# Feed-forward buffers laid over attention's, and the first gate/up pairs moved into attention's last slots

### Which function is being tuned?

```python
def attn(x, Wq, Wk, Wv, Wfc):              # x: (4, 8192, 1024)
    Q = (x @ Wq.T).reshape(b, s, 16, 64)   # K and V alike
    scores = jnp.einsum('bshd,bstd->bsht', Q, K) / math.sqrt(64)
    out = jnp.einsum('bsht,bstd->bshd', softmax(scores), V).reshape(b, s, 1024)
    return out @ Wfc.T

def ffn(x, w_gate, w_up, w_down):          # hidden 3072, weights / 127
    gate = jnp.einsum('bsd,hd->bsh', x, wg)
    up = jnp.einsum('bsd,hd->bsh', x, wu)
    return jnp.einsum('bsh,dh->bsd', silu(gate) * up, wd)

x = x + attn(layernorm(x), ...)
x = x + ffn(layernorm(x), ...)
```

### What does the change do?

All of attention's large SBUF tensors become column ranges of one tensor, `arena`, and the feed-forward's tensors are other views of the same ranges, each taken over when its last user is done (`a_pair`, `a_down`, `hT`, `x2T`, `xy`). The PSUM banks are shared in the same way: gate uses the Q/K banks, up uses the V bank and the bank of the transposes, down uses the banks of scores, output and values. The barrier is gone; single semaphore waits stand at each takeover. The transposed load of the first stripe and three pairs of weights are issued in slot 100, the other weights from slot 120 on. One gate/up pair of the first stripe stands behind PE's attention work in each of the slots 120 to 133, with its silu and product one slot later. For the first seven pairs silu(g) is computed as g/2 (1 + tanh(g/2)): ACT makes the tanh and DVE needs two products of 128x512 in place of one. From pair 7 on, ACT computes Silu as before.

```diff
--- before.py
+++ after.py
+TAIL = 120
+N_TAIL = 14
+N_TANH = 7
...
-        s_phase = sem("s_phase")
-
-        def barrier():
-            with nc.Block() as blk:
-                def meet(e):
-                    e.nop().then_inc(s_phase, 1)
-                    e.wait_ge(s_phase, 5)
-                blk.sync(meet)
-                blk.gpsimd(meet)
-                blk.tensor(meet)
-                blk.scalar(meet)
-                blk.vector(meet)
...
+            arena = sb("arena", [128, 101120], BF16)
+            top_col = [0]
+
+            def place(n):
+                col = top_col[0]
+                top_col[0] += n
+                return col
+
+            def half(col, n, rows=128):
+                return arena[0:rows, col:col + n]
+
+            def full(col, n):
+                return arena[0:128, col:col + 2 * n].bitcast(F32)
...
+            a_pair = ([a_stg + 4096 + 2048 * i for i in range(3)]
+                      + [a_w + 2048 * i for i in range(12)]
+                      + [a_xnT, a_xnT + 2048, a_xn, a_vn]
+                      + [a_qb, a_qb + 2048, a_kb, a_kb + 2048]
+                      + [a_xt + 2048 * 8])
+            wg = [half(col, 1024) for col in a_pair]
+            wu = [half(col + 1024, 1024) for col in a_pair]
+            a_down = ([a_qb + 4096 + 1024 * i for i in range(4)]
+                      + [a_kb + 4096 + 1024 * i for i in range(4)]
+                      + [a_vg + 1024 * i for i in range(4)]
+                      + [a_ee + 1024 * i for i in range(4)]
+                      + [a_wf + 1024 * i for i in range(8)])
+            wd = [half(col, 1024) for col in a_down]
+            hT = half(a_xt + 2048 * 2, 24 * 512)
+            x2T = [half(a_stg, 4096), half(a_xn2, 4096)]
+            xy = [xt[9], xt[0], xt[1], sb("xy3", [128, 1024], F32)[:]]
+            th = xy[3][:, 0:512]
+            sg = [sb(f"sg{i}", [128, 512], BF16) for i in range(2)]
...
+            pTf = e_(nc.psum_tensor("pT", [128, 512], F32))
+            pT = pTf[:, :].bitcast(BF16)
+            pG = pQ
+            pU = [pV, pTf]
+            pD = [pS[0], pS[1], pO, pP]
...
+                    def load_x2(s):
+                        if s == 0:
+                            sy.wait_ge(s_x2s[0], 32)
+                            sy.wait_ge(s_x2s[1], 32)
+                        if s >= 2:
+                            sy.wait_ge(s_u, 24 * (s - 1))
+                            sy.wait_ge(s_x2l[s % 2], 16 * (s // 2))
+                        sy.dma_start_transpose(
+                            x2T[s % 2].rearrange("p (j t) -> p j t", j=8),
+                            d_xn2[s * 512:(s + 1) * 512, :]).then_inc(s_x2l[s % 2], 16)
+
+                    def load_x1(s):
+                        for tb in range(4):
+                            r0 = s * 512 + tb * 128
+                            if s > 0:
+                                sy.wait_ge(s_ys[tb], 16 * s)
+                            sy.dma_start(xy[tb], d_x1[r0:r0 + 128, :]
+                                         ).then_inc(s_x1l[tb], 16)
+
+                    def load_pair(h):
+                        sy.dma_start(wg[h], d_wg[h]).then_inc(s_gu[h], 16)
+                        sy.dma_start(wu[h], d_wu[h]).then_inc(s_gu[h], 16)
+
+                    def load_down(h):
+                        sy.dma_start(wd[h], d_wd[h]).then_inc(s_dw[h // 4], 16)
...
+                        if n == 100:
+                            sy.wait_ge(s_wc, 16 * 72)
+                            sy.wait_ge(s_castd, 20)
+                            load_x2(0)
+                            for h in range(3):
+                                load_pair(h)
+                        if n == TAIL:
+
+                            sy.wait_ge(s_qk, 128)
+                            sy.wait_ge(s_v, 64)
+                        if n == TAIL + 7:
+                            sy.wait_ge(s_t, NM)
+                            sy.wait_ge(s_vst[0], 32 * 16)
+                            sy.wait_ge(s_vst[1], 32 * 16)
+                            sy.wait_ge(s_S, 120)
+                        if TAIL <= n < TAIL + 10:
+                            load_pair(3 + 2 * (n - TAIL))
+                            load_pair(4 + 2 * (n - TAIL))
+                        if n == TAIL + 10:
+                            sy.wait_ge(s_x1s[8], 16 * 3)
+                            sy.wait_ge(s_xn2, 4 * 29)
+                            load_pair(23)
+                            sy.wait_ge(s_S, NS)
+                            for h in range(8):
+                                load_down(h)
+                        if n == TAIL + 13:
+                            sy.wait_ge(s_pv, NS)
+                            for h in range(8, 16):
+                                load_down(h)
                     for i in range(XBUF):
                         sy.wait_ge(s_x1s[i], 16 * ((NM - 1 - i) // XBUF + 1))
                     sy.wait_ge(s_x2s[0], 16 * 16)
                     sy.wait_ge(s_x2s[1], 16 * 16)
+                    sy.wait_ge(s_o, 64)
+                    for h in range(16, 24):
+                        load_down(h)
+                    sy.wait_ge(s_gv, N_TANH)
+                    load_x1(0)
+                    load_x2(1)
...
+                    def gate_up(i):
+
+                        s, h = divmod(i, 24)
+                        if h == 0:
+                            t.wait_ge(s_x2l[s % 2], 16 * (s // 2 + 1))
+                        if i == 0:
+                            t.wait_ge(s_qke, 2 * 128)
+                            t.wait_ge(s_ve, 64)
+                            t.wait_ge(s_te, NM)
+                        if s == 0:
+                            t.wait_ge(s_gu[h], 32)
+                        if 2 <= i < N_TANH + 2:
+                            t.wait_ge(s_gv, i - 1)
+                        elif i >= 2:
+                            t.wait_ge(s_sl, i - 1)
+                        for j in range(8):
+                            mm = t.matmul(pG[h % 2][:], wg[h][:, j * 128:(j + 1) * 128],
+                                          x2T[s % 2][:, j * 512:(j + 1) * 512],
+                                          start=(j == 0), stop=(j == 7))
+                        mm.then_inc(s_g, 1)
+                        if i >= 2:
+                            t.wait_ge(s_h, i - 1)
+                        for j in range(8):
+                            mm = t.matmul(pU[h % 2][:], wu[h][:, j * 128:(j + 1) * 128],
+                                          x2T[s % 2][:, j * 512:(j + 1) * 512],
+                                          start=(j == 0), stop=(j == 7))
+                        mm.then_inc(s_u, 1)
+
+                    def down(k):
+
+                        s, tb, half_ = k // 8, k // 2 % 4, k % 2
+                        if k == 0:
+                            t.wait_ge(s_exp, NS)
+                            t.wait_ge(s_x1, 2 * NM)
+                            t.wait_ge(s_ot, 2 * NS)
+                        if k >= 4:
+                            t.wait_ge(s_y, k - 3)
+                        for h in range(24):
+                            if k == 0 and h % 4 == 0:
+                                t.wait_ge(s_dw[h // 4], 64)
+                            if k % 8 == 0:
+                                t.wait_ge(s_h, 24 * s + h + 1)
+                            mm = t.matmul(pD[k % 4][:],
+                                          hT[:, h * 512 + tb * 128:h * 512 + (tb + 1) * 128],
+                                          wd[h][:, half_ * 512:(half_ + 1) * 512],
+                                          start=(h == 0), stop=(h == 23))
+                        mm.then_inc(s_d, 1)
...
                         if 0 <= n - 3 < NS:
                             values(n - 3)
+                        if TAIL <= n < TAIL + N_TAIL:
+                            gate_up(n - TAIL)
+                    for s in range(8):
+                        for h in range(24):
+                            if 24 * s + h >= N_TAIL:
+                                gate_up(24 * s + h)
+                        for k in range(8 * s, 8 * s + 8):
+                            down(k)
...
+                    def silu(i):
+                        a.wait_ge(s_g, i + 1)
+                        if i < N_TANH:
+
+                            if i >= 1:
+                                a.wait_ge(s_gv, i)
+                            a.activation(th, pG[i % 2][:], AF.Tanh, bias=0.0,
+                                         scale=0.5 * DEQ).then_inc(s_sl, 1)
+                            return
+                        if i >= 2:
+                            a.wait_ge(s_h, i - 1)
+                        a.activation(sg[i % 2][:], pG[i % 2][:], AF.Silu, bias=0.0,
+                                     scale=DEQ).then_inc(s_sl, 1)
...
+                        if TAIL < n <= TAIL + N_TAIL:
+                            silu(n - TAIL - 1)
+                    for i in range(N_TAIL, 192):
+                        silu(i)
...
```

(145 more changed lines are left out.)

### Where does the old version spend its time?

One profiled execution on the slowest core, in us unless ns is written; L12 is line 12 of the kernel. 1 busy time (PEld: TensorE's weight loads), 2 busy tenths in 40 slices (PEclk: granted clock), 3 DMA queues, 4 the chain that ended last, 5 costly groups with the idle time before them and its releaser, 6 DMA issues.

```text
span 1621.9 us, 25959 instructions; the slowest of 8 cores (1612.1 to 1621.9 us)
## 1 busy us (share of the span) xinstructions
PE 1538.1 (95%) x8832; PEld 817.1 (50%) x8832; DVE 617.7 (38%) x1079; ACT 569.3 (35%) x1318; POOL 397.2 (24%) x503
## 2 busy tenths in 40 slices
PE   5799999999999746999999999999999999999999
PEld 2367776776777412444444444444444444444444
DVE  4478878887887731111211211211111111211211
ACT  5588888888888621100100110110110110110110
POOL 2258877877666650000000000000000000000000
PEclk9899999999999967999999999999999999999999
DMA  9978999999543319903003003003003102102001
GB/s 272 207 135 163 177 170 169 189 164 181 135 107 84 85 65 270 301 23 107 1 14 117 1 14 117 1 14 117 0 7 101 24 1 93 38 1 80 24 1 53
DMA packets 205664, 155.01 MB, mean 96 GB/s; under 512 B 171040, under 2 KB 171040, under 8 KB 204384
## 3 DMA queue, kind: packets, MB, share of 16 engines
q1 hardware_dynamic: 202496, 132.14, 30.5%
q0 software_dynamic: 3040, 21.21, 9.3%
HBM read 115.34 MB, written 69.21 MB: 114 GB/s over the span
## 4 chain that ended last, share of the span: by engine, by line
PE 61%; DMA 0%; SPq 0%; DVE 0%; issue 0%; DVEq 0%
PE pG L776 21%; PE pU L784 20%; PE pD L799 20%; DMA wus<-d_wu 0%; SPq L729 0%; DVE xy L832 0%; SPq L743 0%; DVEq L831 0%
## 5 line engine op out<-in xcount | busy, mean ns | idle before, releaser
L813 ACT ACTIVATE sg<-pG 128x512 bf16<-128x512 f32 x192 | 114.6, 597 | 834.6 <-PE pG L776 834.6
L776 PE MATMUL pG<-x2T,wgs 128*128 128x512 bf16 x1536 | 364.5, 380 | 28.0 <-DMA wus<-d_wu 28.0
L784 PE MATMUL pU<-x2T,wus 128*128 128x512 bf16 x1536 | 363.1, 379 | 0.0
L825 DVE TENSOR_TENSOR hT<-sg,pU 128x512 bf16<-128x512 bf16 x192 | 132.0, 688 | 559.8 <-PE pU L784 528.1
L799 PE MATMUL pD<-wds,hT 128*128 128x512 bf16 x1536 | 332.8, 379 | 0.0
L776 PEld LDWEIGHTS pG<-x2T,wgs 128*128 128x128 bf16 x1536 | 150.5, 98 | 210.4 <-issue 30.1
L784 PEld LDWEIGHTS pU<-x2T,wus 128*128 128x128 bf16 x1536 | 150.4, 98 | 181.7 <-issue 0.8
L799 PEld LDWEIGHTS pD<-wds,hT 128*128 128x128 bf16 x1536 | 150.3, 98 | 181.2
L312 POOL TENSOR_SCALAR xn<-xt,mv,rs 128x256 bf16<-128x256 f32 x128 | 156.9, 1227 | 28.4 <-DMA d_xn<-xn 23.0
L585 ACT ACTIVATE ee<-pS,nm 128x128 bf16<-128x128 f32 x512 | 146.4, 368 | 46.8 <-DVE nm L679 43.0
L346 POOL TENSOR_TENSOR aa<-ee,rc 128x512 bf16<-128x512 bf16 x128 | 133.2, 1041 | 112.8 <-DVE rc L670 111.4
(11 more groups left out here) (53 smaller groups left out, 910.0 us busy)
## 6 DMA issues: line engine op xcount, KB each, us to landing
xt<-x SPq DMA_DIRECT2D x32, 512.0 KB, 9.1
d_x<-xt SPq DMA_DIRECT2D x32, 512.0 KB, 8.5
xy<-d_x SPq DMA_DIRECT2D x32, 512.0 KB, 7.3
y<-xy SPq DMA_DIRECT2D x32, 512.0 KB, 2.6
d_v<-vn SPq DMA_DIRECT2D x64, 128.0 KB, 6.8
vg<-d_v SPq DMA_DIRECT2D x32, 256.0 KB, 7.6
d_xn<-xn SPq DMA_DIRECT2D x32, 256.0 KB, 5.8
d_wg<-wg POOLq DMA_DIRECT2D x24, 256.0 KB, 7.8
```

Source lines behind the costliest of these rows:

```text
L776: mm = t.matmul(pG[h % 2][:], wg[:, h * 1024 + j * 128:h * 1024 + (j + 1) * 128], x2T[s % 2][:, j * 512:(j + 1) * 512], start=(j == 0), st ...
L784: mm = t.matmul(pU[h % 2][:], wu[:, h * 1024 + j * 128:h * 1024 + (j + 1) * 128], x2T[s % 2][:, j * 512:(j + 1) * 512], start=(j == 0), st ...
L813: a.activation(sg[i % 2][:], pG[i % 2][:], AF.Silu, bias=0.0, scale=DEQ).then_inc(s_sl, 1)
L825: v.tensor_mul(hT[:, h * 512:(h + 1) * 512], sg[i % 2][:], pU[i % 2][:]).then_inc(s_h, 1)
```

### What were the times without the change?

| | before |
|---|---|
| median of 3 runs | 1630.13 us |
| profiled execution: its own time | 1623.49 us |
| span of its slowest core (core 5) | 1621.9 us |
| spans of the eight cores | 1612.1 to 1621.9 us |
| mean granted TensorE clock, by core | 0.975 to 0.984 |
| PE busy, core 5 | 1538.1 us (95%) |
| DVE, ACT, POOL busy | 617.7, 569.3, 397.2 us |
| gate matmuls `pG` (1536) | 364.5 us, 380 ns each |
| up matmuls `pU` (1536) | 363.1 us, 379 ns each |
| down matmuls `pD` (1536) | 332.8 us, 379 ns each |

### Did it help?

Faster: a run takes 3.4% less time than it did.

The changed kernel takes 0.9663 of the time before (95% interval 0.9635 to 0.9691), 3.4% less: 1573.78 and 1574.11 us, against 1626.57, 1629.68 and 1630.13 us before. The forecast was 1578 us, in a range of 1566 to 1597.

The account below looks back on a forecast made before the run. PE was taken to work through the seam without the hole: first 14 pairs done at 616 us instead of 672, a gain of 56 us, less 4 to 8 us, giving 1578 us, range 1566 to 1597 us.

Parts of the forecast that it names:

- PE's hole of 28.0 us ahead of the first gate matmul goes: Between attention and feed-forward: PE's wait for the last tile, the barrier and first weights, 28.0 us, disappears.
- the pairs fill the idle time of the last slots: Attention's last slots, PE busy 0.63, 0.73, then 0.27 of the time: with the hole's removal, 56 us gained.
- PE's work from slot 120 to the end of the 14th pair is 68 us: From slot 120 at about 548 us: some 20 us of attention plus 48 us of pairs, done at 616 us.
- the 20 us of the estimate: Attention's remaining PE work from slot 120: 8 score and 11 value groups at 0.39 us, 7 output chains at about 1.8.
- The transposed load holds SyncE's queue in the middle of attention: In mid-attention, x2's load holds the queue value tiles need for 4.6 us or more; part of 4 to 8 us off.
- VectorE's load comes close to PE's: In the fullest slots: VectorE about 5 us, PE 5.2 us; part of the 4 to 8 us taken off the gain.
- Pair and attention add up in series: In 14 slots: no overlap, table reloads of 1.28 us, 9.5 us each, about 1640 us; slower by over 2%: chance 0.02.

### Why was the prediction right?

The forecast was 1578 us; the measured time is about 1574 us. **The main cause of the gain is that PE (TensorE's matmuls) now works through the seam between attention and feed-forward.** Attention goes in 128 slots of 32 tokens, and slot 120 is the first into which a gate/up pair of the feed-forward was moved. From the start of slot 120 to the start of the 15th gate/up pair it took 123.4 us before and 69.6 us after, on the slowest core of each profile, and the rest of the feed-forward took 950.1 us in both. Over all cores the time from slot 120 to the end of the execution fell by 51.2 us in the median, and experiments split that sum:

- **About 5 us: the barrier.** With the barrier gone and the layout changed, but all loads late and no pair moved, the kernel took 0.9969 of the time before; the transposed load was issued 2.4 us behind the last store's issue in place of 6.8 us.
- **22.5 us: the early loads.** Issued from slot 100 on, they removed PE's wait for the first weights (28.0 us before, 22.2 us with only the barrier gone, on the slowest cores); with them and no pair moved the kernel took 1596.17 us, 0.9834 of the time before.
- **23.8 us: the fourteen moved pairs**, 9.1 us by the first seven and 14.7 us by the others. They fill time in which PE waited for attention's short chain (18.9 us of waits without them, 4.05 with them), and PE's own work in that stretch takes 65.5 us in place of 74.5, as the granted clock no longer falls.

The ratios of whole times split the gain alike, but less sharply: 5, 22 and 28 us, with 5 us either way on the last.

Point by point:

- *PE's hole of 28.0 us ahead of the first gate matmul goes, and the pairs fill the idle time of the last slots, 56 us together.* Right in kind and nearly in size: 53.8 us on the same core, 51.2 us as the median of the cores. The hole was 23.6 to 28.0 us on the eight cores, so a sum from the slowest one was high.
- *PE's work from slot 120 to the end of the 14th pair is 68 us.* Measured 69.6 us, of which 4.05 us are waits. The fourteen pairs take 48.4 us, so attention's share was 17 us and not the 20 us of the estimate: a group of four score or value matmuls is recorded at 0.39 us, but the next group starts 0.23 us after its start (563.38, 563.61, 563.84 us). That share too large and the waits left out of the sum nearly cancelled.
- *The transposed load holds SyncE's queue in the middle of attention and costs some of 4 to 8 us.* **This step failed.** The load did hold the queue, for 8.10 us on the slowest core, but slots 100 to 120 took 78.1 us before and after, on all eight cores of each. The rows are slot 100's scores of the kernel before, and then slot 100's scores and SyncE's queue of the changed kernel:

```profile
470.32 0.39 PE L439 MATMUL pS<-kb,qb 72*128 72x128 bf16 x4
```

```profile
474.41 0.39 PE L568 MATMUL pS<-arena 72*128 72x128 bf16 x4
```

```profile
476.05 8.10 SPq L301 DMA_TRANSPOSE arena<-d_xn  x1
```

  Slot 120 follows at 548.39 and 552.48 us: 78.1 us in both. What stood behind the load in the queue was issued late, and PE's slots did not lengthen.
- *The slots may be slowed because VectorE's load comes close to PE's, the other part of those 4 to 8 us.* Half right. The slots with tanh do come at 5.6 us where PE alone could do them in 4.8 us on the mean (its scores at 563.38 and 572.92 are two slots apart, before the waits begin). The reason is the order of the steps, not VectorE's load: it is busy for 14.9 of 20 us there. The loop of exponential, tanh, two products, row sum, transposition and maximum runs through ScalarE and VectorE one after the other. 3.0 us of PE's 4.05 us of waits are for evictions that stand in ScalarE's order behind that loop.
- *Pair and attention add up in series, with table loads in every slot, about 1640 us.* It did not happen. The steps overlapped, at 5.6 us per slot where this rival had 9.5, and no load stands beside tanh: the first one comes with the first Silu, at 595.35 us. With Silu in those seven slots too there were 13 loads of 1283 ns and the kernel took 1581.58 us: 12.7 us more from slot 120 to the end, but still far from 1640.

That the total fits so well is in part luck. The forecast took 56 less 4, that is 52 us, off the 1630.13 us of before. The seam gave 51.2 us (53.8 on the slowest core): a sum that was 2 to 5 us too high and a deduction of 4 us, of which the part for SyncE's queue wasn't there, nearly cancelled. The measured times are then 4 us below the forecast, and what the runs show points at scatter, not at the deduction: the ratio of whole times stands for about 55 us, the two profiled executions differ by 49.7 us (1623.49 and 1573.78), and before took 1626.57 to 1630.13 us in the runs that the ratio rests on. In the profiled executions slot 120 also began 2.6 us later after the change (492.5 against 489.9 us after slot 0's scores, median of the cores); the other four kernels, with the same code up to slot 100, gave 484 to 490 us, so this too is taken for scatter between executions.

What stays open: how much of the pairs' 23.8 us is the clock. Without moved pairs the granted clock of TensorE fell to 0.67 in the last slots (a mix of its levels, 2.4 and 1.2 GHz), where PE was a little over half busy; with fourteen it stayed at 1.00. On the slowest core the same matmuls of PE took about 9 us longer without the pairs moved, so by estimate the clock is worth up to about 9 us and the filled waits the other 15. No run filled PE with work that gains nothing otherwise, so the two are not told apart by an experiment.

### What carries over to other kernels?

A seam between two phases costs in two places: the hole at the barrier, and the run-out ahead of it, where the engine that limits the next phase idles between short dependent steps. Here the first was worth 27 us (5 for the barrier, 22.5 for the loads) and the second 23.8 us, and the run-out doesn't show as a hole; look for slices in which the busy share and the granted clock fall. The second can be had only with the first, as the moved pairs need their weights. When work of one phase is put into another's slots, check each engine's order as a loop across engines, not only its load: two table loads in a slot cost 1.9 us of it though ScalarE was idle for longer than that, and choosing a function of the table already loaded was worth more than the extra product that it needs.

### What did the runs show of the hardware that was not expected?

- A transposed load of 1 MB kept SyncE's queue busy for 7.2 to 9.8 us on the eight cores when it was issued in slot 100 amid other traffic (8.10 us on the slowest core, with the DMA engines 94% busy), against 4.0 to 5.3 us in the kernel before, where it was alone; the time from slot 100 to slot 120 stayed at 78.1 us.
- A switch of ScalarE's table from Exp to Silu took 1.3 us from the end of the one to the start of the other, which is its load of 1283 ns and no more.
- With fourteen pairs moved, the time from slot 120 to the end agrees within 0.2 us on all eight cores, and as closely with Silu in the slots, where PE waits 11.8 us on the slowest core. It differed by 7.6 us before, 5.3 us without the barrier, 4.8 us with early loads alone and 4.1 us with seven pairs. What takes the scatter away is not shown; it is not that PE never waits.
